# Cross-attention on new keys and values in one fp32 product instead of three fp16 ones, a block per phase, and four moved pieces of work

**Trace summary.** The page is one execution under the profiler, slowest core; times in us unless marked ns, Lnnn a source line. Parts: engine busy times, 40 slices in busy tenths (PEclk is TensorE's granted clock), DMA queues, the critical chain, the costliest instruction groups (busy, mean ns, idle before and its releaser), DMA issues. The chain is left out here.

```text
span 1349.0 us, 23490 instructions
## 1 busy us (share of the span) xinstructions
PE 1327.4 (98%) x9232; PEld 773.9 (57%) x9232; DVE 1019.0 (76%) x2336; ACT 514.4 (38%) x1268; POOL 384.2 (28%) x304
## 2 busy tenths in 40 slices
PE   8999999999999999999999999999999999999998
PEld 6666666646666666666666666654444434444443
DVE  7444444269988888887888878858999798689594
ACT  4333333253333334343343334320001476666661
POOL 0000000012333222332223322313043296757571
PEclk9999999999999999999999999999999999999999
DMA  9555544541100220012210124155661000000002
GB/s 344 211 207 204 203 188 188 219 179 48 33 21 28 64 64 32 17 32 63 64 32 17 32 64 156 38 140 170 147 234 63 1 1 1 1 0 7 26 1 94
DMA packets 41766, 122.57 MB, mean 91 GB/s; under 512 B 4280, under 2 KB 6968, under 8 KB 34232
## 3 DMA queue, kind: packets, MB, share of 16 engines
q1 hardware_dynamic: 40488, 118.19, 25.8%
q10 hardware_dynamic: 1168, 2.88, 1.0%
HBM read 95.89 MB, written 25.17 MB: 90 GB/s over the span
## 5 line engine op out<-in xcount | busy, mean ns | idle before, releaser
L191 PE MATMUL psum<-xt_hi,hqk_hi 128*128 128x512 f16 x512 | 194.4, 380 | 0.0
L192 PE MATMUL psum<-xt_lo,hqk_hi 128*128 128x512 f16 x512 | 194.0, 379 | 0.0
L193 PE MATMUL psum<-xt_hi,hqk_lo 128*128 128x512 f16 x512 | 194.0, 379 | 0.0
L919 POOL TENSOR_TENSOR hd_rotated<-hd_products 64x512 f32<-64x512 f32 x32 | 40.8, 1274 | 419.7 <-DVE hd_products L1181 419.7
L1576 POOL TENSOR_TENSOR ff_part<-ff_part 128x512 f32<-128x512 f32 x88 | 129.1, 1470 | 79.9 <-DVE ff_part L1708 79.4
L1708 DVE SCALAR_TENSOR_TENSOR ff_part<-psum,gu_scale,ff_part 128x512 f32<-128x512 f32 x176 | 122.6, 743 | 33.1 <-PE psum L1602 28.3
L193 PE MATMUL psum<-hd_wv_hi,xt_lo 128*128 128x256 f16 x512 | 139.6, 273 | 0.0
L192 PE MATMUL psum<-hd_wv_lo,xt_hi 128*128 128x256 f16 x512 | 139.6, 273 | 0.0
L191 PE MATMUL psum<-hd_wv_hi,xt_hi 128*128 128x256 f16 x512 | 139.6, 273 | 0.0
L1601 PE MATMUL psum<-xt_hi,gu 128*128 128x512 f16 x352 | 133.7, 380 | 3.3 <-DVE ff_part L1708 2.7
L1602 PE MATMUL psum<-xt_lo,gu 128*128 128x512 f16 x352 | 133.4, 379 | 0.0
(11 more groups left out here) (202 smaller groups left out, 3094.0 us busy)
## 6 DMA issues: line engine op xcount, KB each, us to landing
xa_kv_t<-in_ctx_t_dram SPq DMA_DIRECT2D x16, 1024.0 KB, 5.4
xa_kv<-in_ctx_dram SPq DMA_DIRECT2D x16, 1024.0 KB, 4.9
w_rows<-in_head_weights_dram SPq DMA_DIRECT2D x10, 1024.0 KB, 8.5
z_scratch<-hd_z_hi SPq DMA_DIRECT2D x32, 256.0 KB, 2.6
z_scratch<-hd_z_lo SPq DMA_DIRECT2D x32, 256.0 KB, 3.3
hqk_lo<-z_scratch SPq DMA_DIRECT2D x8, 1024.0 KB, 7.5
w_rows<-z_scratch SPq DMA_DIRECT2D x8, 1024.0 KB, 8.0
xn<-in_x_dram SPq DMA_DIRECT2D x8, 512.0 KB, 4.1
```

The lines of the kernel that those rows point to most:

```text
L191: pe.matmul(out, lh, rh, start=(first and i == 0), stop=False)
L192: pe.matmul(out, lh, rl, start=False, stop=False)
L193: last = pe.matmul(out, ll, rh, start=False, stop=(final and i == k - 1))
```

**Old kernel.**

- median of 3 runs: 1349.24 us (1348.4 to 1350.77)
- the profiled execution's own time: 1350.77 us
- its span: 1349.0 us
- TensorE matmul busy: 1327.4 us, 98%
- VectorE busy: 1019.0 us, 76%
- ScalarE busy: 514.4 us, 38%
- GpSimd busy: 384.2 us, 28%
- DMA: 122.57 MB, mean 91 GB/s
- cross-attention: 0 to about 292 us on TensorE

**Task.**

```python
x = x + xattn(layernorm(x), ctx, ctx, wq, wk, wv, wo)     # 512 wide, one head
x = x + attn(layernorm(x), W_Q, b_Q, ..., W_O, b_O)       # 16 heads of 128, rope, causal
x = x + ffn(layernorm(x), packed fp4 gate/up and down)    # 1408 hidden, RMS at the end

# xattn
q, k_new, v_new = x @ wq.T, x @ wk.T, x @ wv.T
k, v = concat([k_cache, k_new]), concat([v_cache, v_new]) # 256 + 64 keys
attn = softmax(q @ k.T / sqrt(512))
out = (attn @ v) @ wo.T
# ffn
h = silu(gate) * up
y = h @ w_down.T
return y / sqrt(mean(y * y) + 1e-6)
```

**Change tried.** In the cross-attention the new values are kept in fp32 (v_new), the block-diagonal probabilities become a third fp32 block of probs_t, and one fp32 product takes the place of three fp16 ones; VectorE's own_lo and v_lo splits are gone, and ScalarE and VectorE move one v half each. The cross-attention and the heads get a Block of their own, each opened behind the phase's set-up. In the heads VectorE makes low_wv(1, 2) and low_wv(1, 3) ahead of the last multiply of the first step, and waits for the stored x1 before it scales the biases. In the merge x1's third tile is loaded one step earlier. In the ffn the RMS root and the finish of tile t-2 stand six units earlier. The signatures lose their block argument, which is left out here.

```diff
@@ -222,12 +222,11 @@
 
         xt_hi, xt_lo = (a[:, :, :].rearrange("p k t -> p (k t)").rearrange("p (n k t) -> p n k t", n=2, k=KD) for a in (x1_t_hi, x1_t_lo))
         q_t, k_t = sb("q_t", [P, 2, KD, HALF_TILE], F32), sb("k_t", [P, 2, KD, HALF_TILE], F32)
-        v_hi, v_lo = sb("v_hi", [P, 2, D], F16), sb("v_lo", [P, 2, D], F16)
+        v_new = sb("v_new", [P, 2, D], F32)
         kv = sb("kv", [P, 2, 4, D], F32)
         kv_t = sb("kv_t", [P, 2, 2, KD, KV], F32)
         probs = sb("probs", [P, 2, KV + S], F32)
-        probs_t = sb("probs_t", [P, 2, 2, P], F32)
-        own_hi, own_lo = sb("own_hi", [P, 2, P], F16), sb("own_lo", [P, 2, P], F16)
+        probs_t = sb("probs_t", [P, 2, 3, P], F32)
         top, low_top = sb("top", [P, 2], F32), sb("low_top", [P, 2], F32)
         total, inv_total = sb("total", [P, 2], F32), sb("inv_total", [P, 2], F32)
         att = sb("att", [P, 2, D], F32)
@@ -243,7 +242,6 @@
         x1_ln_step, x1_ready = sem("x1_ln_step"), sem("x1_ready")
         top_found, low_top_ready = sem("top_found"), sem("low_top_ready")
         x1_t_hi_done = sem("x1_t_hi_done")
-        v_hi_done, probs_t_done = sem("v_hi_done"), sem("probs_t_done")
         inv_ready, att_hi_done = sem("inv_ready"), sem("att_hi_done")
         identity_loaded, zeros_set = sem("identity_loaded"), sem("zeros_set")
@@ -276,6 +274,8 @@
 
         def block_of(i):
             return slice(i * P, (i + 1) * P)
+
+        block = ctx.enter_context(nc.Block())
 
         @block.sync
         def _(sp):
@@ -431,15 +431,12 @@
 
             def attend(j, p):
                 unit = ("att", p)
-                pe.wait_ge(probs_t_done, 2 * j + p + 1)
                 banks.wait_moved(pe, j, ("probs", p))
                 banks.wait_moved(pe, *made(j, "v", p))
                 pe.wait_ge(kv_loaded[p], 16 * (j + 1))
                 banks.wait_room(pe, j, unit)
                 b = banks.bank(j, unit)
-                for left, right in ((own_hi, v_hi), (own_hi, v_lo), (own_lo, v_hi)):
-                    pe.matmul(psum[:, b, :], left[:, p, :], right[:, p, :], start=(right is v_hi and left is own_hi), stop=(left is own_lo),
-                              skip_group_check=True)
+                pe.matmul(psum[:, b, :], probs_t[:, p, 2, :], v_new[:, p, :], start=True, stop=True, skip_group_check=True)
                 for i in range(2):
                     for s in range(2):
                         last = pe.matmul(psum[s * S:(s + 1) * S, b, :], probs_t[:, p, i, s * S:(s + 1) * S],
@@ -547,7 +544,7 @@
             def move_v(j, p):
                 t, unit = made(j, "v", p)
                 banks.wait_filled(act, t, unit)
-                act.activation(v_hi[:, p, :], psum_of(t, unit), ACT.Copy, scale=unscale).then_inc(v_hi_done, 1)
+                banks.moves(act.activation(v_new[:, p, :], psum_of(t, unit), ACT.Copy, scale=unscale), t, unit)
 
             weight_hi(0)
             for i in range(2):
@@ -559,8 +556,7 @@
             for i in range(2):
                 first_half(1, i)
             weight_hi(3)
-            for p in range(2):
-                move_v(0, p)
+            move_v(0, 0)
 
             act.wait_ge(zeros_set, 1)
@@ -575,10 +571,11 @@
                 for p in range(2):
                     unit = ("probs", p)
                     banks.wait_filled(act, j, unit)
+                    act.activation(probs_t[:, p, 0:2, :].rearrange("p a b -> p (a b)"), psum_of(j, unit, KV), ACT.Copy)
                     for s in range(2):
                         own = slice(s * S, (s + 1) * S)
-                        act.activation(own_hi[own, p, own], psum[own, banks.bank(j, unit), KV + s * S:KV + (s + 1) * S], ACT.Copy)
-                    act.activation(probs_t[:, p, :, :].rearrange("p a b -> p (a b)"), psum_of(j, unit, KV), ACT.Copy).then_inc(probs_t_done, 1)
+                        last = act.activation(probs_t[own, p, 2, own], psum[own, banks.bank(j, unit), KV + s * S:KV + (s + 1) * S], ACT.Copy)
+                    banks.moves(last, j, unit)
                 if not last_tile:
                     move_qk(j + 1, 1, 0)
                 head_hi(j)
@@ -593,8 +590,6 @@
                     banks.wait_filled(act, j, ("turn", p))
                     act.activation(att_hi[:, p, :, :].rearrange("p a b -> p (a b)"), psum_of(j, ("turn", p)), ACT.Copy,
                                    scale=AS).then_inc(att_hi_done, 1)
-                if not last_tile:
-                    move_v(j + 1, 1)
                 if j + 2 < NH:
                     for i in range(2):
                         first_half(j + 2, i)
@@ -641,11 +636,10 @@
 
             def move_v(j, p):
                 t, unit = made(j, "v", p)
-                dve.wait_ge(v_hi_done, 2 * j + p + 1)
-                banks.moves(dve.scalar_tensor_tensor(v_lo[:, p, :], psum_of(t, unit), unscale, v_hi[:, p, :], ALU.mult, ALU.subtract), t, unit)
-
-            dve.memset(own_hi[:, :, :], 0.0)
-            dve.memset(own_lo[:, :, :], 0.0).then_inc(zeros_set, 1)
+                banks.wait_filled(dve, t, unit)
+                banks.moves(dve.tensor_scalar(v_new[:, p, :], psum_of(t, unit), unscale, None, ALU.mult), t, unit)
+
+            dve.memset(probs_t[:, :, 2, :], 0.0).then_inc(zeros_set, 1)
             normalize(0)
             weight_lo(0)
             for i in range(2):
@@ -658,8 +652,7 @@
             for i in range(2):
                 second_half(1, i)
             weight_lo(3)
-            for p in range(2):
-                move_v(0, p)
+            move_v(0, 1)
 
             for j in range(NH):
                 last_tile = j == NH - 1
@@ -674,13 +667,6 @@
                     dve.reciprocal(inv_total[:, p:p + 1], total[:, p:p + 1]).then_inc(inv_ready, 1)
                 if not last_tile:
                     move_qk(j + 1, 0, 1)
-                for p in range(2):
-                    dve.wait_ge(probs_t_done, 2 * j + p + 1)
-                    for s in range(2):
-                        own = slice(s * S, (s + 1) * S)
-                        last = dve.tensor_tensor(own_lo[own, p, own], psum[own, banks.bank(j, ("probs", p)), KV + s * S:KV + (s + 1) * S],
-                                                 own_hi[own, p, own], ALU.subtract)
-                    banks.moves(last, j, ("probs", p))
                 if j + 2 < NH:
                     normalize(j + 2)
                 elif last_tile:
@@ -696,8 +682,7 @@
                                                          att_hi[:, p, :, :].rearrange("p a b -> p (a b)"), ALU.mult, ALU.subtract),
                                 j, ("turn", p))
                 if not last_tile:
-                    for p in range(2):
-                        move_v(j + 1, p)
+                    move_v(j + 1, 1)
                 if j + 2 < NH:
                     for i in range(2):
                         second_half(j + 2, i)
@@ -1152,19 +1139,19 @@
                     dve.wait_ge(xt_hi_done, nth * KD + (k + 1))
                     banks.moves(dve.tensor_tensor(xt_lo[:, k, :], psum_of(("x", k)), xt_hi[:, k, :], ALU.subtract), ("x", k))
 
+            wait_x1_stored(dve)
+
+            def low_wv(c, k):
+                cols = V_COLS[c]
+                dve.wait_ge(w_hi_done, min(c, 2) * KD + k + 1)
+                dve.scalar_tensor_tensor(wv_lo[:, k, cols], wv_rows[k][:, cols], WS, wv_hi[:, k, cols],
+                                         ALU.mult, ALU.subtract).then_inc(w_lo_done, 1)
+
             dve.wait_ge(small_loaded_z_stored, 16 * HEADS_SMALL)
             dve.tensor_scalar(bias[:, :, :, :].rearrange("p a b q -> p (a b q)"), bias[:, :, :, :].rearrange("p a b q -> p (a b q)"),
                               XS * WS, None, ALU.mult).then_inc(bias_scaled, 1)
             dve.tensor_scalar(bias_v[:, :], bias_v[:, :], AS, None, ALU.mult).then_inc(bias_scaled, 1)
             dve.wait_ge(bias_scaled, 2)
-            wait_x1_stored(dve)
-
-            def low_wv(c, k):
-                cols = V_COLS[c]
-                dve.wait_ge(w_hi_done, min(c, 2) * KD + k + 1)
-                dve.scalar_tensor_tensor(wv_lo[:, k, cols], wv_rows[k][:, cols], WS, wv_hi[:, k, cols],
-                                         ALU.mult, ALU.subtract).then_inc(w_lo_done, 1)
-
             for k in range(KD):
                 low_wv(0, k)
@@ -1248,6 +1235,9 @@
                     low_wv(1, 1)
                 if s.proj:
                     multiply(s, 1, 0)
+                    if not s.att:
+                        low_wv(1, 2)
+                        low_wv(1, 3)
                     multiply(s, 1, 1)
                     if s.att:
                         side_work(s)
@@ -1261,8 +1251,6 @@
                 if s.proj:
                     low_values(s.a + 1, 0)
                 if not s.att:
-                    low_wv(1, 2)
-                    low_wv(1, 3)
                     for k in range(KD):
                         low_wv(2, k)
                 elif s.t == 0 and s.pair in (0, 1, 2):
@@ -1362,13 +1350,14 @@
```

(33 more changed lines are left out.)

**After the run.** New time over old: 1.0063, so slower.

The changed kernel takes 1357.62 us (median of 3, 1357.37 to 1358.47) against 1349.24 us before: 8.4 us slower, a ratio of 1.0063 with a 95% interval of 1.0049 to 1.0078. The profiled execution of the changed kernel took 1361.96 us (span 1359.9 us), the longest of twelve executions; their median is 1358.48 us. Its waits are read with that in mind.

What follows compares the result with a forecast made beforehand. TensorE was taken to bound the kernel, without a gap in the cross-attention. Products 3.2, last-tile waits minus 1.3, block 2.3, heads minus 0.8 summed to plus 3.4 us; forecast 1352.4 us, range 1347.5 to 1356.

Steps and rivals of the forecast that it cites:

- moves beside a busy TensorE cost nothing: Merge and ffn: the moves there stand beside a busy TensorE and were priced at nothing.
- its 1.9 us for the cross-attention: Cross-attention: about plus 3.2 us for 16 fp32 products, about minus 1.3 us for shorter waits in the last tile.
- its 2.3 for the block: Boundary to the heads: a Block's end makes every engine wait, estimated at plus 2.3 us of idle TensorE.
- the 0.8 it took off in the heads: First head pair: two splits moved into idle time shorten TensorE's 1.18 us wait for probabilities, about 0.8 us off.
- The reading of eight half-width records as two pairs side by side: Cross-attention: four half-width fp32 products take 1.87 us as two side-by-side pairs, so one full-width product costs 0.93 against 0.74.
- 1.3 us for the waits in the last tile: Cross-attention's last tile: TensorE's 0.57 us and 1.53 us waits shrink without VectorE's splits, about minus 1.3 us together.

**Why the prediction was wrong.**

It forecast 1352.4 us, plus 3.2 us over the kernel before, within 1347.5 to 1356 (its terms add up to plus 3.4); the kernel took 1357.62 us, plus 8.4. The way was right, the size was not, and the time lies outside the range.

**The step that failed: moves beside a busy TensorE cost nothing.** The prediction gave zero to the earlier RMS root in the ffn and to the earlier load in the merge. With both put back the kernel took 1352.30 us; the two moves are 5.3 of the 8.4 us. That 1352.30 us is also where the rest of the forecast ended is partly luck: its 1.9 us for the cross-attention measured 0.8, its 2.3 for the block 2.1, and the 0.8 it took off in the heads did not come. A TensorE without a gap shows that the other engines are in time where their work stands now. It doesn't show how far they may slip.

**The main cause is the RMS root in the ffn, 3.4 to 3.6 us.** With the root alone put back the time fell from 1357.62 to 1353.99 us; put forward alone, with the x1 load late, it rose from 1352.30 to 1355.66 us; against the median of all twelve executions of the changed kernel, 1358.48 us, putting it back is worth 4.5 us. In the third tile of the ffn the layernorm of the next tile has its two steps at units 4 and 6. The root of an earlier tile stood at units 11 and 13 and was put at 5 and 7, between and behind them. VectorE there in the changed kernel, whose ffn begins 6.6 us later than before in this execution, timeline (start us, us, engine, line; L1697 is the sum that frees TensorE's banks, L127 to L131 small steps of an inverse root):

```profile
1202.96 1.41 DVE L1697 SCALAR_TENSOR_TENSOR ff_part<-psum,gu_scale,ff_part 128x512 f32<-128x512 f32 x2 [0.34 <-PE psum L1591]
...
1206.42 1.41 DVE L1697 SCALAR_TENSOR_TENSOR ff_part<-psum,gu_scale,ff_part 128x512 f32<-128x512 f32 x2
1207.75 0.16 DVE L1730 TENSOR_SCALAR ff_rms_var<-ff_squares 128x4 f32<-128x4 f32 x1
...
1208.15 1.13 DVE L127 TENSOR_SCALAR ff_rms_y<-ff_rms_half 128x4 int32<-128x4 int32 x1
1209.31 1.07 DVE L129 TENSOR_TENSOR ff_rms_y<-ff_rms_y 128x4 f32<-128x4 f32 x1
...
1211.41 1.40 DVE L1697 SCALAR_TENSOR_TENSOR ff_part<-psum,gu_scale,ff_part 128x512 f32<-128x512 f32 x2
...
1213.12 1.13 DVE L131 SCALAR_TENSOR_TENSOR ln_y<-ln_y 128x4 f32<-128x4 f32 x1
...
1215.08 1.41 DVE L1697 SCALAR_TENSOR_TENSOR ff_part<-psum,gu_scale,ff_part 128x512 f32<-128x512 f32 x2
...
1217.95 1.08 DVE L129 TENSOR_TENSOR ff_rms_y<-ff_rms_y 128x4 f32<-128x4 f32 x1
...
1220.07 1.40 DVE L1697 SCALAR_TENSOR_TENSOR ff_part<-psum,gu_scale,ff_part 128x512 f32<-128x512 f32 x2
```

The sums start at 1202.96, 1206.42, 1211.41, 1215.08 and 1220.07 us: 3.5, 5.0, 3.7 and 5.0 us apart, with steps of the layernorm's root and of the RMS root in turn between them. Before, the same view has the layernorm's two stretches with a short one between (3.5, 1.9 and 4.6 us), then sums 1.9 to 2.7 us apart in which VectorE catches up, and only then the first stretch of the RMS root (1215.74 to 1220.73 us):

```profile
1196.42 1.41 DVE L1708 SCALAR_TENSOR_TENSOR ff_part<-psum,gu_scale,ff_part 128x512 f32<-128x512 f32 x2 [0.34 <-PE psum L1602]
...
1199.89 1.41 DVE L1708 SCALAR_TENSOR_TENSOR ff_part<-psum,gu_scale,ff_part 128x512 f32<-128x512 f32 x2
...
1201.82 1.41 DVE L1708 SCALAR_TENSOR_TENSOR ff_part<-psum,gu_scale,ff_part 128x512 f32<-128x512 f32 x2
...
1206.43 1.41 DVE L1708 SCALAR_TENSOR_TENSOR ff_part<-psum,gu_scale,ff_part 128x512 f32<-128x512 f32 x2
...
1208.35 1.40 DVE L1708 SCALAR_TENSOR_TENSOR ff_part<-psum,gu_scale,ff_part 128x512 f32<-128x512 f32 x2
...
1211.09 1.40 DVE L1708 SCALAR_TENSOR_TENSOR ff_part<-psum,gu_scale,ff_part 128x512 f32<-128x512 f32 x2
...
1213.01 1.40 DVE L1708 SCALAR_TENSOR_TENSOR ff_part<-psum,gu_scale,ff_part 128x512 f32<-128x512 f32 x2
...
1215.74 1.40 DVE L1708 SCALAR_TENSOR_TENSOR ff_part<-psum,gu_scale,ff_part 128x512 f32<-128x512 f32 x2
...
1220.73 1.40 DVE L1708 SCALAR_TENSOR_TENSOR ff_part<-psum,gu_scale,ff_part 128x512 f32<-128x512 f32 x2
```

Four sums take 11.9 us before (1196.42 to 1208.35) and 17.1 us in the changed kernel (1202.96 to 1220.07). VectorE falls 5.2 us further behind, and TensorE has to wait for a bank, timeline of PE:

```profile
1220.87 0.39 PE L1590 MATMUL psum<-xt_hi,gu 128*128 128x512 f16 x1 [2.21 <-DVE ff_part L1697]
...
1222.14 0.63 PE L1590 MATMUL psum<-xt_hi,gu 128*128 128x512 f16 x1
1222.57 0.63 PE L1591 MATMUL psum<-xt_lo,gu 128*128 128x512 f16 x1
...
1225.38 0.38 PE L192 MATMUL psum<-down_lo,wo_hi 128*128 128x512 f16 x1
1225.60 0.38 PE L193 MATMUL psum<-down_hi,wo_lo 128*128 128x512 f16 x1
```

It stands 2.21 us until the sum of 1220.07 us, then runs products at 0.43 us from start to start (1222.57 - 1222.14 = 0.43), twice the 0.22 us of full speed (1225.60 - 1225.38). The granted clock of 1220 to 1225 us was 0.68: a part of it, behind the stand, was at the 1.2 GHz level, and it was back at 2.4 GHz at about 1225 us. In the profile with the x1 load put back the wait of 2.2 us was the same, some 4 us earlier in time, and no half clock followed it (view of windows: stretch, its us, PE busy, granted clock, DMA share, GB/s):

```profile
1215.00:1220.00 5.00, 3.16 (x14) 1.00 0.00 0
1220.00:1225.00 5.00, 5.00 (x24) 1.00 0.01 2
```

So the ffn, from its first turn to its last high by high product, took 279.5 us before, 282.2 us with the wait alone, and 283.8 us with wait and half clock. With the early root only in the last tile, which has no layernorm beside it, the kernel took 1353.06 us against 1352.30 us without it; it had no such wait, and its ffn took 279.5 us again, as did those of the kernels without any early root (279.3 to 279.6). What costs is the early root in the third tile, beside the layernorm, and not the early place as such. The first finish of an earlier tile comes at 1223.36 us, behind the wait, so the finishes that moved along did not make it.

**Why the small steps weigh so much.** A step of an inverse root that takes 0.16 to 0.17 us otherwise takes 1.1 us beside a GpSimd operation. VectorE's steps at 1208.15 us (1.13 us) and 1209.31 us (1.07 us) end at 1209.28 and 1210.38 us; GpSimd's two, timeline of POOL of the changed kernel, end at 1209.24 and 1210.35 us:

```profile
1207.97 1.27 POOL L1565 TENSOR_TENSOR ff_part<-ff_part 128x512 f32<-128x512 f32 x1 [2.20 <-DVE ff_part L1697]
1209.20 1.15 POOL L1570 TENSOR_TENSOR hqk_lo<-ff_hidden,hqk_lo 128x512 f16<-128x512 f32 x1
```

VectorE's step ends as GpSimd's does, within 0.04 us. The Trainium skill, page SBUF — State Buffer, section SBUF: two separate sides, calls the port pair that the two share "an exclusive lock, not a bandwidth split", taken by a VectorE operation in a 2-port perf mode, or by one with two SBUF inputs against a GpSimd operation that reads SBUF. The trace agrees for the step at 1209.31 us, which has two such inputs. The step at 1208.15 us has one and is stretched likewise; in which mode it ran no run shows. Four steps of the RMS root between 1206.42 and 1220.07 us are stretched so, by some 0.95 us each. No run here took GpSimd's work away, so that it is the lock which makes the 2.2 us is argued from the ends, and not shown alone.

**The early load of x1 in the merge costs about 2 us, loosely.** With it put back, and all else as changed, the time went from 1357.62 to 1355.66 us; with it put forward, and the root where it had been, from 1352.30 to 1353.99 us. The intervals of each pair overlap; the two pairs agree in sign and size. In the profiled execution of the changed kernel SyncE issued it (L1344) right behind the z that the next step needs (L1332), timeline of SP:

```profile
958.57 0.80 SPq L1332 DMA_DIRECT2D w_rows<-z_scratch  x2
959.41 0.43 SPq L1344 DMA_DIRECT2D hqk_hi<-x_scratch  x1
```

The DMA engines were full in 970 to 975 us (share 1.02), and TensorE stood 4.09 us for z, with half clock behind it (0.43 us from start to start), timeline of PE:

```profile
983.35 0.61 PE L799 MATMUL psum<-wo_hi,w_rows 128*128 128x512 f16 x1 [4.09 <-DMA w_rows<-z_scratch]
983.75 0.63 PE L800 MATMUL psum<-wo_lo,w_rows 128*128 128x512 f16 x1
```

That is one way in which it can cost, but not shown as its usual one: a second execution with the early load had no wait for z and its merge took 169.5 us, the same as two with the late load and no wait. Other profiles with the late load had waits of 0.4, 0.6, 1.4 and 1.7 us. How the 1.7 to 2.0 us come about on the whole stays open. The load's bytes were not varied.

**The block of its own, right in kind and near in size.** The prediction gave it 2.3 us of idle TensorE, since a block's end waits for VectorE's last addition and the issue of the last store. The trace shows 1.70 us of TensorE standing for its sequencer, until 293.73 us; the addition ends at 292.76 us and the issue at 293.11 us. Before, the heads had begun at once. Added to the fp32 product the block took the time from 1350.07 to 1352.15 us, 2.1 us, with intervals that touch. The stand is not the whole account: in the two profiled executions the heads begin 1.6 us later and take 0.9 us less (TensorE's wait for the first probabilities falls from 1.2 to 0.5 us), and the merge is 1.3 us longer with a longer wait for z, one that varies among executions. How this comes to 2.1 us in the medians stays open.

**The fp32 product, right in mechanism, too dear in sum.** The reading of eight half-width records as two pairs side by side held: a full-width product takes 0.95 to 1.06 us against 0.74 for three fp16 ones, so plus 0.2 to 0.3 us, 16 times. The prediction took off 1.3 us for the waits in the last tile and left plus 1.9; alone the change brought 1350.07 us, plus 0.8, which its interval does not tell from nothing. Both waits vanished (0.57 and 1.53 us) and with the second the half clock behind it: the 16 turns took 1.91 us, not 2.94, a term that the prediction left out.

**VectorE's splits put forward, wrong.** The prediction took off 0.8 us, since two pieces of 0.4 us would move into idle time. With the block and VectorE's old order the kernel took 1352.15 us, with the new order 1352.30. The pieces did not stay at 0.4 us (L1147 on wo_hi and wo_lo): timelines of DVE and of POOL at the start of the heads in the changed kernel,

```profile
303.51 1.49 DVE L1147 SCALAR_TENSOR_TENSOR hd_wv_lo<-wo_hi,hd_wv_hi 128x256 f16<-128x256 f32 x1
304.92 1.49 DVE L1147 SCALAR_TENSOR_TENSOR hd_wv_lo<-wo_lo,hd_wv_hi 128x256 f16<-128x256 f32 x1
```

```profile
303.45 1.26 POOL L906 TENSOR_TENSOR hd_rotated<-hd_products 64x512 f32<-64x512 f32 x1
304.77 1.35 POOL L907 TENSOR_TENSOR hd_rotated<-hd_products 64x512 f32<-64x512 f32 x1
```

Beside GpSimd's additions the two moved pieces take 1.49 us each; before, behind the additions, they took 0.42 us each. In four of five profiles with the new order TensorE then waits 1.1 us for the rotated products that come behind them, with the old order 0.2 us at most, and it gains nothing at the probabilities, where behind a block it waits 0.5 us with either order. In those four profiles the heads take 600.0 us, against 598.8 with the block and the old order.

**What to carry to other kernels.**

Where TensorE has no gap, the others' work is in time but not free to move: before a piece of VectorE's work is moved, add up what stands between two operations that free a bank in the new place, and keep serial chains such as two inverse roots out of neighbouring units. Price each VectorE operation with what GpSimd does in its new place, since 0.42 us became 1.49. And take sizes from medians: the one profiled execution here gave the two moves 9.3 us by its stages, where leaving both out brought 5.3 in the medians.

**What the hardware showed that was not expected.**

Some VectorE operations stretch to the end of a GpSimd operation beside them, or 0.3 us past it: 0.16 us became 1.07 and 1.13 us, 0.42 became 1.49 us. The same 2.2 us stand of TensorE was followed by half clock in one execution (granted 0.68 in the 5 us around its end and behind it) and by none in another (1.00); between the two the ffn differs by 1.6 us. TensorE's wait for one z load of the merge varied between 0 and 4.1 us among the profiled executions; the two with the early load, the same program up to there, had 0 and 4.1.
